# Inverse over kx for a quarter of the columns as an even and an odd half sum on two row halves of TensorE

### Which function is being tuned?

```python
def _gn(v, G=16, eps=1e-5):
    g = v.reshape(B_, H_, W_, G, C_ // G)
    m = jnp.mean(g, axis=(1, 2, 4), keepdims=True)
    s = jnp.var(g, axis=(1, 2, 4), keepdims=True)
    return ((g - m) / jnp.sqrt(s + eps)).reshape(v.shape)

# layer 0: modes ky < 32 and |kx| up to 32, a 32x32 complex matrix per mode
x_ft = jnp.fft.rfftn(x, axes=(1, 2), norm='ortho')
out_ft[:, :32, :32] = einsum('bxyi,ioxy->bxyo', x_ft[:, :32, :32], w1)
out_ft[:, -32:, :32] = einsum('bxyi,ioxy->bxyo', x_ft[:, -32:, :32], w2)
L0 = jnp.fft.irfftn(out_ft, s=(256, 256), axes=(1, 2), norm='ortho')

# layer 1: the modes of a disc of radius 16 (idx0, idx1), w = w_re + 1j * w_im
y_fft[:, idx0, idx1] = einsum('bfi,fio->bfo', rfft2(x)[:, idx0, idx1], w)
L1 = jnp.fft.irfft2(y_fft, axes=(-3, -2))

x = x + L0(_gn(x))
x = x + L1(_gn(x))
```

### What does the change do?

Rows of u are ordered so that rows 0 to 63 hold the even kx and rows 64 to 127 the odd kx; the constant bh follows. Row h + 128 of the image has the same even sum as row h, and the odd sum with its sign turned. Six of the eight steps of a turn stay as they were, with quarters 0 to 2 of both t. Steps 3 and 4 now handle quarter 3 of both t: each has two matmuls of 512 columns, one over the 64 even rows and one over the 64 odd rows, and VectorE adds the even sum to both slots, then adds the odd sum to one and subtracts it from the other. A store of the slot t = 0 waits for step 4.

```diff
+                bh[g % 2, 0, g // 2, half, q] = np.cos(ang)
+                bh[g % 2, 1, g // 2, half, q] = -np.sin(ang)
...
-        pl = work_mem[:, 12288:16384].rearrange("p (o d n) -> p o d n", o=C, d=2)
+        pl = work_mem[:, 12288:16384].rearrange("p (o a d n) -> p o a d n", o=C, a=2, d=2)
...
-                copy(pl[:, :, d, 16 * m:16 * m + 16].rearrange("p o n -> p n o"),
-                     bank(first_bank + n).rearrange("p (n o) -> p n o", o=C)).then_inc(tr_saved[n], 1)
+                copy(pl[:, :, :, d, 8 * m:8 * m + 8].rearrange("p o a n -> p a n o"),
+                     bank(first_bank + n).rearrange("p (a n o) -> p a n o", a=2, o=C)).then_inc(tr_saved[n], 1)
...
+        def turn_of(t, quarter):
+            return 4 if quarter == 3 else 5 * t + quarter
...
-                    for e in range(0, 4, step):
+                    quarters = range(0, 4, step) if (t, parts) != (1, 4) else (3, 0, 1, 2)
+                    for e in quarters:
                         last = e + step - 1
-                        sp.wait_ge(y_taken[last % 2], 16 * p + 4 * n + 2 * t + last // 2 + 1)
+                        turn = max(turn_of(t, q) for q in range(e, last + 1))
+                        sp.wait_ge(y_taken[turn % 2], 16 * p + 4 * n + turn // 2 + 1)
...
-                            cols = slice(2048 * h, 2048 * h + 2048) if (m, t) == (turns - 1, 1) else slice(0, 4096)
+                            cols = slice(2048 - 2048 * h, 4096 - 2048 * h) if (m, t) == (turns - 1, 1) else slice(0, 4096)
...
                     for d in range(2):
-                        last = nc.tensor.matmul(bank(2 * (e % 2) + d), bh[:, P * t:P * t + P],
-                                                uu[:, 1024 * j + 512 * d:1024 * j + 512 * d + 512],
-                                                start=True, stop=True)
+                        if e in (3, 4):
+                            rows, at = slice(64 * d, 64 * d + 64), 3072 + 512 * (e - 3)
+                            last = nc.tensor.matmul(bank(2 * (e % 2) + d), bh[rows, 0:P], uu[rows, at:at + 512],
+                                                    start=True, stop=True)
+                        else:
+                            t, at = e // 4, 1024 * (e % 5) + 512 * d
+                            last = nc.tensor.matmul(bank(2 * (e % 2) + d), bh[:, P * t:P * t + P], uu[:, at:at + 512],
+                                                    start=True, stop=True)
...
+                def add(p, n, parts=1):
+                    s = 2 * (n % 2)
+                    for e in range(8):
+                        if e in (0, 3):
+                            t = e // 3
+                            dve.wait_ge(xd_in[s + t], 16 * (2 * p + n // 2 + 4))
+                        if parts == 2 and e == 5:
                             dve.wait_ge(half_in, 16)
...
+                        if e in (3, 4):
+                            at = 3072 + 512 * (e - 3)
+                            both = [ring[s + t][:, at:at + 512] for t in range(2)]
+                            even, odd = bank(2 * (e % 2)), bank(2 * (e % 2) + 1)
+                            for piece in both:
+                                nc.vector.tensor_tensor(piece, even, piece, ALU.add).then_inc(even_added, 1)
+                            for t, (piece, op) in enumerate(zip(both, (ALU.add, ALU.subtract))):
+                                dve.wait_ge(even_added, 16 * p + 4 * n + 2 * (e - 3) + t + 1)
+                                last = nc.vector.tensor_tensor(piece, piece, odd, op)
+                            last.then_inc(y_taken[e % 2], 1)
+                        else:
+                            t, q = e // 4, e % 5
+                            piece = ring[s + t][:, 1024 * q:1024 * q + 1024]
+                            nc.vector.tensor_tensor(piece, bank(2 * (e % 2), 2), piece,
+                                                    ALU.add).then_inc(y_taken[e % 2], 1)
```

More of the change, by code:

```diff
@@ L167, in constants @@
     put("fi", fi)
-    bh = np.zeros((2, SLOTS, NQ, H))
+    bh = np.zeros((2, 2, NGX // 2, 2, NQ, H))
     for g in range(NGX):
@@ L173, in constants @@
                 ang = th * ((kx_of(q, g, half) * np.arange(H)) % H)
-                bh[0, 2 * g + half, q] = np.cos(ang)
-                bh[1, 2 * g + half, q] = -np.sin(ang)
+                bh[g % 2, 0, g // 2, half, q] = np.cos(ang)
+                bh[g % 2, 1, g // 2, half, q] = -np.sin(ang)
     put("bh", bh)
@@ L371, in spectral_layers @@
         half_in = sem("half_in")
+        even_added = sem("even_added")
         out_stored = [sem(f"out_stored{n}") for n in range(4)]
@@ L1383, in over_ky @@
                             last = nc.tensor.matmul(ps[:, at:at + P],
-                                                    pl[rows, 4 * e + c, :, :].rearrange("p d n -> p (d n)"),
+                                                    pl[rows, 4 * e + c].rearrange("p a d n -> p (a d n)"),
                                                     fi[rows, P * wh:P * wh + P], start=True, stop=True)
@@ L1389, in over_kx @@
                 def over_kx(m, e):
-                    t, j = e // 4, e % 4
                     if e == 0:
@@ L1460, in add @@
                             dve.wait_ge(y_banked[e % 2], 4 * r * p + r * n + e // 2 + 1)
-                        piece = ring[s][:, 1024 * j:1024 * j + 1024]
-                        nc.vector.tensor_tensor(piece, bank(2 * (e % 2), 2), piece,
-                                                ALU.add).then_inc(y_taken[e % 2], 1)
+                        if e in (3, 4):
[13 more added lines that the diff above has]
+                                                    ALU.add).then_inc(y_taken[e % 2], 1)
                 for e in range(8):
@@ L1468, in _ @@
                     for n in range(4):
-                        for t in range(2):
-                            add(p, n, t)
+                        add(p, n)
                 for n in range(4):
-                    for t in range(2):
-                        add(B // 2 - 1, n, t, 2 if (n, t) == (3, 1) else 1)
+                    add(B // 2 - 1, n, 2 if n == 3 else 1)
         out_b = out.rearrange("b (t p) (v w) c -> b v t p (w c)", p=P, w=P)
```

### What did one profiled run look like?

One profiled execution on the slowest core, in us unless ns is written; L12 is line 12 of the kernel. 1 busy time (PEld: TensorE's weight loads), 2 busy tenths in 40 slices (PEclk: granted clock), 3 DMA queues, 4 the chain that ended last, 5 costly groups with the idle time before them and its releaser, 6 DMA issues.

```text
span 1277.1 us, 31757 instructions
## 1 busy us (share of the span) xinstructions
PE 1209.5 (95%) x13240; PEld 752.0 (59%) x13240; DVE 789.7 (62%) x1055; ACT 497.6 (39%) x776; POOL 493.9 (39%) x476
## 2 busy tenths in 40 slices
PE   4999999999999799976899999999999999999995
PEld 2566566656665699976855455555554545555542
DVE  5787877687768678786554544555445454454544
ACT  1444444444444579951324233242332424324220
POOL 6877777777777545552301030110301111011000
PEclk9999999999999999998899999999999999999998
DMA  9988988887889468837368999999999999999998
GB/s 365 346 329 341 346 304 346 330 346 302 348 327 287 86 111 143 141 48 236 101 230 340 415 430 425 424 426 420 430 425 427 422 421 430 426 426 422 426 426 371
DMA packets 150862, 426.00 MB, mean 334 GB/s; under 512 B 98624, under 2 KB 98752, under 8 KB 134896
## 3 DMA queue, kind: packets, MB, share of 16 engines
q1 hardware_dynamic: 139280, 288.71, 61.4%
q0 software_dynamic: 11488, 135.88, 25.9%
HBM read 290.35 MB, written 134.22 MB: 332 GB/s over the span
## 4 chain that ended last, share of the span: by engine, by line
PE 47%; DMA 3%; DVE 0%; DVEq 0%; issue 0%; ACT 0%; POOL 0%
PE ps L1398 34%; PE ps L1383 11%; PE ps L480 2%; DMA right_mem<-x 2%; DMA out<-right_mem 1%; DVE right_mem L1462 0%; DVEq L1320 0%; ACT work_mem L1425 0%; POOL right_mem L1354 0%
## 5 line engine op out<-in xcount | busy, mean ns | idle before, releaser
L1398 PE MATMUL ps<-work_mem,ct 128*128 128x512 f32 x1024 | 477.3, 605 | 5.5 <-DVE right_mem L1462 2.9
L1014 DVE BATCH_NORM_STATS2 right_mem<-work_mem 128x512 f32 (+1 forms) x512 | 307.0, 680 | 104.5 <-DMA work_mem<-x 104.0
L1398 PEld LDWEIGHTS ps<-work_mem,ct 128*128 128x128 f32 x1024 | 181.9, 189 | 195.2 <-issue 142.1
L1462 DVE TENSOR_TENSOR right_mem<-ps,right_mem 128x1024 f32<-128x1024 f32 x128 | 156.4, 1224 | 225.0 <-PE ps L1398 158.9
L1425 ACT COPY work_mem<-ps 128x512 f32<-128x512 f32 x248 | 133.5, 588 | 356.5 <-PE ps L1383 356.5
L693 PE MATMUL ps<-work_mem,ct 128*32 128x512 f32 x1024 | 248.0, 605 | 0.0
L1462 DVE TENSOR_TENSOR left_mem<-ps,left_mem 128x1024 f32<-128x1024 f32 x128 | 156.7, 1225 | 91.3 <-PE ps L1398 86.9
L1383 PEld LDWEIGHTS ps<-ct,work_mem 64*128 64x128 f32 x2048 | 126.8, 191 | 93.0 <-issue 92.8
L507 POOL TENSOR_TENSOR right_mem<-work_mem 128x1024 f32<-128x1024 f32 x64 | 153.2, 2394 | 67.6 <-PE ps L701 44.1
L507 POOL TENSOR_TENSOR ct<-work_mem 128x1024 f32<-128x1024 f32 x64 | 153.4, 2397 | 36.1 <-PE ps L701 36.0
L1383 PE MATMUL ps<-ct,work_mem 64*128 64x128 f32 x2048 | 150.1, 288 | 1.6 <-PEq L493 1.6
(11 more groups left out here) (140 smaller groups left out, 1133.2 us busy)
## 6 DMA issues: line engine op xcount, KB each, us to landing
work_mem<-x SPq DMA_DIRECT2D x128, 1024.0 KB, 9.0
out<-right_mem SPq DMA_DIRECT2D x31, 2048.0 KB, 13.3
left_mem<-x POOLq DMA_DIRECT2D x30, 2048.0 KB, 14.7
out<-left_mem SPq DMA_DIRECT2D x30, 2048.0 KB, 15.3
right_mem<-x POOLq DMA_DIRECT2D x29, 2048.0 KB, 14.7
work_mem<-w SPq DMA_DIRECT2D x64, 256.0 KB, 4.6
left_mem<-x POOLq DMA_DIRECT2D x8, 512.0 KB, 7.0
right_mem<-x POOLq DMA_DIRECT2D x8, 512.0 KB, 8.6
```

What stands on the lines that cost most here:

```text
L1014: last = nc.vector.bn_stats(bn[:, 4 * i + 2 * k + wh, 6 * g:6 * g + 6], xr[:, 2 * wh:2 * wh + 2, :, CG * g:CG * g + CG])
L1398: last = nc.tensor.matmul(bank(2 * (e % 2) + d), bh[:, P * t:P * t + P], uu[:, 1024 * j + 512 * d:1024 * j + 512 * d + 512], start=True, s ...
L1462: nc.vector.tensor_tensor(piece, bank(2 * (e % 2), 2), piece, ALU.add).then_inc(y_taken[e % 2], 1)
```

### How fast was the old version?

| | us |
|---|---|
| median of 3 runs | 1281.19 (1279.73 to 1281.47) |
| the profiled execution | 1278.91, span 1277.1 |
| PE busy | 1209.5 (95% of the span) |
| DVE busy | 789.7 (62%) |
| ACT busy | 497.6 (39%) |
| L1398, matmuls of over_kx | 477.3 in 1024 records |
| L1462, adds of VectorE | 156.4 and 156.7, mean 1.22 each |

### What happened to the run time?

Change in run time: +2.4%.

The kernel after takes 1311.37 us (median of 4, 1307.29 to 1314.03), the kernel before 1281.33 us beside it: a ratio of 1.0237, 95% interval 1.0221 to 1.0253. It is 2.4% slower, some 30 us, and outside the forecast range. The profiled execution has a span of 1312.2 us against 1277.1.

The account below looks back on a forecast made before the run. The prediction took the DMA engines as the bound from about 700 us on, so only ramp and tail counted: 1281.2 + 1 + 1 = about 1283 us, 80% range 1274 to 1294.

Parts of the forecast that it names:

- The bound: Inverse stage from about 700 us on: DMA engines full, share 1.01 at 423 GB/s, so a faster TensorE only waits for x.
- the 55 us forecast: Steps 3 and 4 on TensorE: split step 0.86 us instead of 1.71, 1.7 us less per turn, 55 us over 32 turns.
- the ramp: At 684 to 690 us: t = 0 store about 3.5 us later, DMA idles 2 us more, less about 1 us won by TensorE.
- the tail: At the end: last t = 0 store leaves near 1266.6 instead of 1259.96, last load comes sooner; about 1 us net.
- the three chances: Chances for the whole kernel's time: faster 0.21, within 0.2% 0.35, slower 0.44.
- VectorE's price: Steps 3 and 4: one add of 1.23 us becomes four half-width adds of 0.61 to 0.7, 2.5 to 2.8 us per step.
- turns without over_ky: Steps 5 and 6 wait for banks VectorE still holds, eating the gain; the first turn may become 1 us longer.

### Why was the prediction wrong?

**The main cause.** The last stage is bound by the DMA engines, and the change makes every turn hold its slots of the ring of x for longer. A slot is now stored only when two steps that also need the other slot's x are through on VectorE, and each of these two steps takes VectorE 2.4 us instead of 1.2. In the 500 us from 740 to 1240 us the DMA engines moved 200.89 MB instead of 212.72 MB, 402 GB/s instead of 425, which is 28 us of the 35.1 us between the profiled spans. They were not idle: they needed longer for the same bytes. With the same matmuls and the same VectorE work, but slots stored and loaded in two pieces (three quarters and one quarter) that do not wait for one another, the kernel ran at 424 GB/s and took 1281.85 us, as before the change (ratio 1.0011, 0.9999 to 1.0023).

**The bound was right.** The forecast said that from 700 us on TensorE's gain would buy nothing because the DMA engines are full. In the kernel with the finer pieces TensorE was busy for 468 of 500 us instead of 500, and the time is that of before. The matmuls themselves did what was expected: from start to start, a step of two matmuls on 64 rows side by side held TensorE for 0.86 us (998.91 to 999.77), where a full step in an unbroken run held it for 1.71 us (1238.12 to 1239.83 on VectorE). The Trainium skill (TensorEngine Tiling (Array Packing), Theoretical Speedup) gives up to 2x for a contraction of at most 64 rows; this trace agrees, with 1.71 over 0.86, which is 2.0x. TensorE's busy time fell by only 29 us all the same, and not by the 55 us forecast: the full steps, which did not change, took 2.00 us each on average instead of 1.86, part of them at the lower granted clock.

**The step that failed** is the one that put the whole cost of the later store on the ramp, the start of the last stage (+1 us net), and on the tail, its last turn (+1 us), and took full DMA engines in between as a fixed rate. The direction, slower, was given the largest of the three chances (0.44), but the forecast moved by 2 us where 30 were measured, so the direction is no proof of its working. A DMA share of 1.01 at 423 GB/s was taken to mean that nothing could lower the rate. It can be lowered: between 1006 and 1010 us the kernel after has a share of 1.00 at 299 GB/s, in a stretch in which one load follows another and the store of the finished slot is held until 1006.47. Moving only the store of the t = 0 slot by one step, with no change in compute, already cost 7 us (1290.01 us, ratio 1.0055). The stretch that the forecast put at nothing lost most: the 28 us from 740 to 1240 us, and before it 2 us more from 700 to 740 us, where the rate fell from 416 to 392 GB/s. The ramp was of the size forecast (from 640 to 700 us the rate fell from 286 to 280 GB/s, under 1 us); the last turn grew by 3.3 us, where the forecast had 1.

**Where the 30 us come from, by part.** The order of steps alone (full 128-row matmuls and VectorE work as before, but steps 3 and 4 serving both slots) took 1293.56 us, ratio 1.0101: 13 us. The half-row matmuls in that order, with only the even sum added, gave 1.0104: no difference beyond the intervals (1.0063 to 1.0140 and 1.0082 to 1.0127). Adding and subtracting the odd sum brings it to 1.0237: 17 us more. The forecast had VectorE's price right, 2.4 us per step against 2.5 to 2.8, and saw that it holds banks in turns without over_ky. It did not see that the same time holds slots back in every turn.

**Not VectorE's load as such, nor the clock.** Four half-width VectorE operations per turn, put where they hold neither a bank nor a store, left the kernel without the odd sum at 1294.62 us (ratio 1.0123 beside 1.0104, intervals overlapping). The mean granted clock of TensorE fell from 1.00 to 0.96 between 740 and 1240 us, in eight stretches at 1.2 instead of 2.4 GHz, each of which began during or within 1 us after a wait of TensorE for banks of 2.3 to 6.8 us. With the finer pieces it was 0.97, and the kernel lost nothing, so the clock does not set the time here.

**What stays open.** The finer pieces change two things: a slot is freed earlier, and more and smaller transfers are under way at once. Which of the two keeps the DMA engines at 424 GB/s was not separated. The finer pieces were not tried on the kernel before either; as no kernel here moved more than its 425 GB/s from 740 to 1240 us, they would probably gain little there. And it is open why the packets of loads take longer when slots are held. The number of transfers under way does not explain it alone: counted in the traces from issue to landing, it was 3.0 on average before and 2.6 after, but in the time with exactly three under way the rate was 426 GB/s before and 404 after.

### What carries over to other kernels?

Where the DMA engines are the bound, ask of a change first when it lets each buffer go, and only then what it computes: a saved matmul was worth nothing here, and slots held a few microseconds longer in each turn cost 2.4%. Steps that need two buffers at once tie their stores together; it can pay to cut store and load at the place where the tie begins, as the pieces of three quarters and one quarter did here. The Trainium skill (Trainium Kernel Development and Optimization, Best Practices) warns that tiling TensorE speeds up compute but not the evacuation of PSUM; the trace agrees: each split step saved 0.85 us on TensorE and added 1.2 us on VectorE.

### What did the runs show of the hardware?

- The DMA share is not the rate. It stayed between 0.99 and 1.01 while the rate over 500 us was 425, 419, 415 or 402 GB/s, and in 4 us it was 1.00 at 299 GB/s. To judge DMA engines, read the GB/s beside the share.
- It is the loads whose packets stretched: from 740 to 1240 us a 16 KB packet of a load took 624 ns before and 671 ns after on average, one of a store 614 and 625 ns. Of the 41 windows of 2 us under 360 GB/s of the kernel after, 19 carried loads alone and 3 stores alone. Loads alone are not always slow: 19 such windows of the kernel before averaged 414 GB/s.
- The Trainium skill (DMA: Bandwidth & Descriptors, Where 436 GB/s comes from) puts the ceiling of the SBUF ports at 435 GB/s and reports 425 GB/s measured for one load of 16 MB. The 424 to 425 GB/s held here by one core for 500 us, with loads and stores together, agree. The same passage has about 358 GB/s as a core's limit at the HBM, and says that it binds between HBM and SBUF; for this one core the measurement is above that, and the measurement decides.
- Splitting 2 MB transfers into 1.5 and 0.5 MB cost no rate: 424 GB/s against 425.
